# Sixteen unrolled batches, or a loop on the device over pairs of batches, in a kernel for attention and a binarized FFN

### Which function is being tuned?

```python
x = L0_attn_x                                    # (16, 1024, 256)
n = layernorm(x)
Q, K, V = n @ Wq.T + bq, n @ Wk.T + bk, n @ Wv.T + bv
scores = Q @ K.T / sqrt(256) * gaussian_mask     # mask over the keys
x = x + softmax(scores) @ V @ Wo.T + bo
n = layernorm(x)
h = gelu(n @ (alpha1 * sign(w1)).T + b1)         # 1024 hidden values
x = x + h @ (alpha2 * sign(w2)).T + b2
```

### Which lines change?

The Python loop over sixteen batches becomes, on each of the five engines, a loop on the device over PAIRS - 1 = 7 pairs (`Fori`), with two batches in its body, and the last pair behind it in straight code. In the loop the batch number `b = 2 * i + s` comes from a register, so that the value which a semaphore is compared with, such as `T * b + q + 1`, and the address of a batch in DRAM are worked out on the engine that uses them. Tile addresses on the chip stay constants, since they depend only on `s`. The arithmetic, the order of the instructions that compute, and the buffers are as before.

```diff
+    PAIRS = B // 2
 ...
-            def store_and_load(b, s, more):
+            def store_and_load(i, s, more):
+                b = 2 * i + s
                 for n in range(N2):
                     sp.wait_ge(y_set, T * b + TH * (n + 1))
                     sp.dma_start(out_v[b, :, n * TH:(n + 1) * TH, :],
 ...
-            for b in range(B):
-                store_and_load(b, b % 2, b < B - 2)
+            with sp.Fori(0, PAIRS - 1) as i:
+                store_and_load(i, 0, True)
+                store_and_load(i, 1, True)
+            store_and_load(PAIRS - 1, 0, False)
+            store_and_load(PAIRS - 1, 1, False)
 ...
-            def batch(b, s, more):
-                r, loads = 1 - s, (b + 1) // 2 + 1
+            def batch(i, s, more):
+                b = 2 * i + s
+                r, loads = 1 - s, i + 1 + s
                 row_max(b, 1)
 ...
-            for b in range(B):
-                batch(b, b % 2, b < B - 1)
+            with pe.Fori(0, PAIRS - 1) as i:
+                batch(i, 0, True)
+                batch(i, 1, True)
+            batch(PAIRS - 1, 0, True)
+            batch(PAIRS - 1, 1, False)
```

More of the change, by code:

```diff
@@ L286, in batch @@
                         add_bias(b + 1, 1 - s, t)
-            for b in range(B):
-                batch(b, b % 2, b < B - 1)
+            with pool.Fori(0, PAIRS - 1) as i:
+                batch(i, 0, True)
+                batch(i, 1, True)
+            batch(PAIRS - 1, 0, True)
+            batch(PAIRS - 1, 1, False)
         @block.scalar
@@ L415, in batch @@
                 load_table(b, ACT.Exp)
-            for b in range(B):
-                batch(b, b % 2, b < B - 1)
+            with act.Fori(0, PAIRS - 1) as i:
+                batch(i, 0, True)
+                batch(i, 1, True)
+            batch(PAIRS - 1, 0, True)
+            batch(PAIRS - 1, 1, False)
         @block.vector
@@ L643, in batch @@
                 scale_outputs(b, range(T))
-            for b in range(B):
-                batch(b, b % 2, b < B - 1)
+            with dve.Fori(0, PAIRS - 1) as i:
+                batch(i, 0, True)
+                batch(i, 1, True)
+            batch(PAIRS - 1, 0, True)
+            batch(PAIRS - 1, 1, False)
         @block.tensor
```

### What does the profiler show before the change?

How to read it: one execution, slowest core, us unless ns; L and a number is a source line. 1 busy time by engine, 2 the same in 40 slices (tenths; PEclk the granted TensorE clock), 3 DMA queues, 4 the chain that set the end, 5 groups by cost and what they waited for, 6 DMA issues and landing times.

```text
span 1562.2 us, 23228 instructions
## 1 busy us (share of the span) xinstructions
PE 1547.5 (99%) x9421; PEld 1362.7 (87%) x9421; DVE 1167.6 (75%) x2034; ACT 654.8 (42%) x838; POOL 485.2 (31%) x713
## 2 busy tenths in 40 slices
PE   8999999999999999999999999999999999999998
PEld 6888898898888888888888888889888888888887
DVE  8685867858688586886868768586785868858676
ACT  5352443624435243353533535334362443524333
POOL 4133151332413333132431413315133241333314
PEclk9999999999999999999999999999999999999999
DMA  4001001010000101001010010100101000010000
GB/s 155 1 1 55 1 14 41 1 55 1 35 21 1 55 1 55 1 1 55 1 55 1 14 42 1 55 1 14 41 1 55 1 28 27 1 55 1 28 1 28
DMA packets 10022, 38.98 MB, mean 25 GB/s; under 512 B 942, under 2 KB 3260, under 8 KB 7996
## 3 DMA queue, kind: packets, MB, share of 16 engines
q1 hardware_dynamic: 9888, 37.49, 6.4%
q10 hardware_dynamic: 28, 0.01, 0.0%
HBM read 20.72 MB, written 16.78 MB: 24 GB/s over the span
## 4 chain that ended last, share of the span: by engine, by line
PE 89%; DVE 8%; DMA 1%; ACT 1%; issue 0%; SPq 0%; POOL 0%; POOLq 0%; DVEq 0%
PE ps L695 21%; PE ps L716 15%; PE ps L869 10%; PE ps L718 8%; PE ps L705 7%; PE ps L731 7%; PE ps L732 7%; DVE gl L508 4%; DVE gh L506 3%; PE ps L673 2%; PE ps L670 2%; PE ps L682 2%; PE ps L671 2%; PE ps L683 2%; PE ps L685 2%; PE ps L740 2%
## 5 line engine op out<-in xcount | busy, mean ns | idle before, releaser
L363 ACT ACTIVATE pth<-ps 128x1024 fp32r<-128x1024 f32 x128 | 131.4, 1026 | 408.6 <-PE ps L705 408.6
L716 PE MATMUL ps<-vhl,pth 128*128 128x512 f32 x1024 | 268.5, 404 | 0.0
L731 PE MATMUL ps<-sgn,gh 128*128 128x256 f32 x1024 | 240.2, 281 | 0.8 <-DVE ys L515 0.4
L358 ACT ACTIVATE prob<-ps,nmax 128x1024 f32<-128x1024 f32 x128 | 142.4, 1113 | 232.6 <-PE ps L732 228.1
L732 PE MATMUL ps<-sgn,gl 128*128 128x256 f32 x1024 | 236.8, 277 | 0.0
L245 POOL TENSOR_TENSOR ve<-mv,eps 128x1 f32<-128x1 f32 x128 | 24.5, 191 | 657.7 <-DVE mv L492 657.7
L464 DVE TENSOR_REDUCE nmax<-ps 128x1 f32<-128x1024 f32 x128 | 156.5, 1223 | 82.3 <-PE ps L695 81.4
L716 PEld LDWEIGHTS ps<-vhl,pth 128*128 128x128 f32 x1024 | 182.9, 189 | 34.2
L469 DVE TENSOR_TENSOR ptl<-ps,pth 128x1024 fp32r<-128x1024 f32 x128 | 156.6, 1223 | 67.8 <-ACT pth L363 67.8
L731 PEld LDWEIGHTS ps<-sgn,gh 128*128 128x128 f32 x1024 | 192.5, 188 | 6.4 <-DVE ys L515 4.1
L732 PEld LDWEIGHTS ps<-sgn,gl 128*128 128x128 f32 x1024 | 192.5, 188 | 0.6
(11 more groups left out here) (112 smaller groups left out, 2768.2 us busy)
## 6 DMA issues: line engine op xcount, KB each, us to landing
out_dram<-xin SPq DMA_DIRECT2D x32, 512.0 KB, 2.6
xin<-in_L_attn_x_dram SPq DMA_DIRECT2D x15, 1024.0 KB, 4.8
xin<-in_L_attn_x_dram SPq DMA_DIRECT2D x2, 512.0 KB, 4.6
w1s<-in_L_ffn_w_dram SPq DMA_DIRECT2D x1, 1024.0 KB, 10.2
w2s<-in_L_ffn_w_dram SPq DMA_DIRECT2D x1, 1024.0 KB, 12.2
mask_bc<-mask_dram SPq DMA_DIRECT2D x1, 512.0 KB, 7.1
wk<-in_L_attn_Wk_dram SPq DMA_DIRECT2D x1, 256.0 KB, 5.3
wq<-in_L_attn_Wq_dram SPq DMA_DIRECT2D x1, 256.0 KB, 5.6
```

Source lines behind the costliest of these rows:

```text
L358: act.activation(two(prob[:, q % 2, :]), slot(q % 2), ACT.Exp, bias=nmax[:, q:q + 1], accum_out=rsum[:, q:q + 1]).then_inc(exp_set, 1)
L363: act.activation(two(pth[:, q % 2, :]), ps[:, PT_BANK:PT_BANK + 2, :], ACT.Copy).then_inc(pth_set, 1)
L716: pe.matmul(bank, pth[:, q % 2, tile(t)], vhl[:, t, :, :], start=t == 0, stop=False)
L731: pe.matmul(bank, gh[:, j, tile(t)], sgn2[:, j, :], start=j == 0, stop=False)
```

### How fast was the old version?

| what | value |
|---|---|
| time, median of 3 runs | 1567.1 us (1564.02 to 1568.04) |
| time of the profiled execution | 1564.02 us |
| its span in the trace | 1562.2 us |
| granted TensorE clock | 1.00 of full speed |
| TensorE (PE) busy | 1547.5 us (99%), 9421 matmuls |
| VectorE (DVE) busy | 1167.6 us (75%), 2034 instructions |
| ScalarE (ACT) busy | 654.8 us (42%), 838 instructions |
| GpSimd (POOL) busy | 485.2 us (31%), 713 instructions |
| DMA queues that load instructions | 106 packets, 1.48 MB, 0.4% of the engines' span |

### Did it help?

Run time went up by 0.81%.

The changed kernel takes 1578.34 us (median; 1577.24 to 1581.0), the kernel before 1566.11 us beside it: ratio 1.0081, 95% interval 1.0068 to 1.0093. That is 12.2 us, 0.8%, slower, and the interval lies wholly above 1.

The account below looks back on a forecast made before the run. TensorE was taken to bound the kernel from batch to batch. 1567 us before, plus 18 us for TensorE's jumps back and 4 us for register arithmetic, gave 1589 us, range 1569 to 1625 us.

Parts of the forecast that it names:

- 4 us for register arithmetic: Ahead of some sixty waits a batch on TensorE, more on VectorE: 0.3 us a batch over fourteen batches, a guess.
- TensorE full, nothing to gain: In a one-batch stretch TensorE is busy 95.95 of 96.00 us, so removing the longer instruction stream can hardly gain.
- Seven jumps: At the loop's end each engine jumps back seven times; on TensorE this costs 7 x 2.6 = 18 us.
- 2.6 us bare for each: At TensorE's jump back, reloading code takes 2.6 us, the shortest transfer from issue to landing, with none of it hidden.
- Nothing for the other engines' jumps: At the jump back, other engines jump in their slack (ScalarE idle 15.21 us, VectorE 2.32 us): counted as nothing.

### Why was the prediction right in direction and too high in size?

The prediction said slower, 1589 us within 1569 to 1625 us: 18 us for seven jumps of TensorE at 2.6 us, 4 us for register arithmetic, nothing for the other engines. The measured time is 1578.3 us, 12.2 us slower instead of 22.

**The main cause.** At the end of each pass TensorE jumps back to code that is not at hand and waits for it. Its trace shows six branches of 3.3 us, of which 1.7 us pass under matmuls already queued, and 1.6 to 1.8 us in which its matmuls fall behind: 9.9 us of the 12.2. With a loop on TensorE alone, the other engines in straight code, the kernel took 1577.0 us against 1567.1 before. That the wait is for the code at the target, and not for the jump, is shown from three sides. In each of the six branches one 16 KB packet of instructions starts about 1.0 us in, takes 0.93 to 0.98 us, and the branch ends 1.3 to 1.4 us after it has landed. Six jumps a few instructions back, put into the straight kernel at the same places, took 0.21 to 0.23 us each without such a packet, and the kernel 1568.3 us with them. And a prefetch hint for the jump on TensorE and on VectorE, with the loops as they are, brought 1567.6 us, ratio 1.0001 to the kernel before. The Trainium skill, "Runtime: NRT & Kernel Launch", section "Instruction fetch mechanics", states the rule: "A taken branch whose target isn't in the current 2-page window forces a DMA fetch of the target page before execution can continue". The trace agrees on the fetch: the far jump took 3.3 us with a packet in it and the near one 0.2 without, and the looped program loaded 1.81 MB of code instead of 1.48; the size of the window is not measured here. The Trainium skill, "Advanced Engine Details and Errata", section "Control Flow Timing", gives about 108 ns for a compare-and-branch; here a near one recorded 207 to 232 ns when taken and 76 when not, so the measurement is to be used.

**TensorE full, nothing to gain: right.** It was busy 95.95 to 95.98 of 96 us in a stretch of one batch before, and it still is in the stretches without a jump (95.95 and 96.00). Shorter code was worth nothing.

**Seven jumps: a miscount.** Seven passes have six jumps back. The seventh comparison leaves the loop, took 0.08 us and left 0.12 us between two matmuls, as in straight code. This alone was 2.6 us of the sum.

**2.6 us bare for each: the term that was mis-sized.** The wait for code was sized by the shortest DMA transfer of the page, 2.6 us for 512 KB of output, and taken as wholly bare. The branch took more, 3.3 us, and less of it showed, 1.65 us on average, because TensorE's queue held 1.7 us of matmuls. The two errors partly cancelled, which was luck. The term should have been 6 x 1.65 = 9.9 us instead of 18.

**Nothing for the other engines' jumps: right in the sum, wrong in the reason.** The prediction read 2.3 us of idle time on VectorE at this place and let its jump vanish there. VectorE needs 2.8 to 3.1 us to go on, and in the kernels where TensorE did not wait it paused a second time, for about 1.6 us, at three of the six jumps. With loops on every engine but TensorE the kernel took 1573.4 us, 6.3 us more than before, as TensorE waited for VectorE's low parts of the softmax weights and fell 0.7 to 1.3 us behind at each jump. In the changed kernel none of this shows, since TensorE's own wait pushes its scores back: VectorE now idles 4.08 us there, where it idled 2.32, and its jump of 2.8 us fits in. It came to light as soon as TensorE's wait was taken away: with the hint on TensorE alone the kernel stayed at 1573.6 us, and only the hint on VectorE as well removed the rest. ScalarE and GpSimd went on 0.23 to 0.27 us after their jumps, and with the two hints, where these jumps remain, nothing of the loss was left.

**4 us for register arithmetic: not there.** The prediction put register instructions ahead of some sixty waits a batch. The trace has fewer, 18 a batch on TensorE and 20 on VectorE, of some 0.03 to 0.07 us each. From the first tile of batch 0 to the end of batch 1, two batches with all of them, TensorE's matmuls did not fall behind: they ran 2.15 us behind those of the kernel before at the start and 2.14 us at the end. With the two hints, where all this arithmetic remains, the ratio to the straight kernel was 1.0001 (0.9991 to 1.001). With four batches in the body, and so twelve of the sixteen batches still with registers but two jumps, it lost 4.65 us, near a third of 12.2 us (4.1) and far from six sevenths (10.5).

**What stays open.** At the six jumps the trace shows 9.9 us; the medians differ by 12.2 us, and the interval of the ratio begins at 10.6 us. About 2 us of that have no place that the traces show. The profile of the changed kernel does fall another 1.8 us behind between the jumps, in steps of up to 0.4 us, but this is not the loop's doing. The straight kernel with six near jumps falls 1.9 us behind in the same way against the same profile of before, and that profile is of a run of 1564.02 us, the shortest of all 38 runs of the kernel before. Also open is why TensorE's branch still takes 1.2 to 1.8 us with the hint, when no packet of instructions starts during it.

### What carries over to other kernels?

Price a loop on the device by its taken jumps, one fewer than its passes, and for each engine by itself: the time of a far jump (3.3 us on TensorE, 2.8 on VectorE here) less what the engine has queued or idles at that place, with a second wait for code soon after it possible (1.6 us on VectorE here). When two engines restart at once, the longer wait hides most of the other, so that removing one exposes the other; look for the engine that waits next before expecting the whole gain. A prefetch hint at the head of the body, on the two engines with more than 300 instructions in theirs, made a loop over pairs of batches as fast as straight code.

### What did the runs show of the hardware that was not expected?

- TensorE had 1.7 us of matmuls queued when its sequencer reached the jump, some 15 of the 0.11 us that each takes there. With the hint the branch still took 1.2 to 1.8 us, and no more than 0.24 us of it showed.
- ScalarE and GpSimd, with under 150 instructions in their bodies, went on 0.23 to 0.26 us after their jump without any hint, VectorE with 326 after 2.8 us, and after 0.26 to 0.31 us with one.
- TensorE's far jump took the time of its instruction packet and 2.3 to 2.4 us more, in each of the 14 such jumps of three kernels: 3.3 to 3.4 us with a packet of 0.93 to 0.98 us, 3.5 us with one of 1.10 or 1.15 us, 3.7 to 3.8 us with one of 1.35 us. The last two were the jumps of the body of four batches.
- VectorE's second pause is a second wait for code. With loops on every engine but TensorE it came at three of six jumps, and ended 1.4 us after another 8 KB packet of instructions had landed; with the hint on VectorE these packets and the pause were gone.
